# A vision tower's embedding on one core: position rows added by TensorE, evictions shared with ScalarE, an 18-row product made full height

## The edit

- For the tiles that ScalarE evicts (all four of a group in groups 0 to 7, two of four in groups 8 to 15) TensorE first multiplies a unit matrix with `add_h` and `add_l`, the bias and position rows in two float16 parts (384 columns each), into the same bank; ScalarE then evicts with a plain scaling. VectorE evicts the other tiles as before.
- The 18-row product uses all 128 rows of `es`; the weights `w_of` are four copies of `w_x` with the rows of the other groups set to zero.
- The power chain is dealt out over eight groups rather than five, and the tap products move from groups 5 to 10 to groups 8 to 13.
- `h` and the small statistics tiles have three buffers rather than two; GpSimd's four small operations a group become two, and two small ones go to VectorE. The first fold and the first low rows stand ahead of the preparation of `w_lo`; the unit matrix is loaded at the start.

```diff
+XG = C * GT
+EARLY, FEW = 8, 2
+NH = 3
...
+def by_act(g):
+
+    return GI if g < EARLY else FEW
+
+
+def evictions(g, m):
+
+    a = sum(by_act(n) for n in range(g))
+    if m >= GI - by_act(g):
+        return "h_act", a + m - (GI - by_act(g)) + 1
+    return "h_dve", GI * g - a + m + 1
+
+
+def all_evictions(g):
+
+    a = sum(by_act(n) for n in range(g + 1))
+    return (("h_act", a), ("h_dve", GI * (g + 1) - a))
...
-        half = spare[:, 0:4 * C * GT // 2 + 4 * GT // 2].bitcast(F16)
-        xh = [half[:, i * C * GT:(i + 1) * C * GT].rearrange("p (c t) -> p c t", c=C) for i in range(2)]
-        xl = [half[:, i * C * GT:(i + 1) * C * GT].rearrange("p (c t) -> p c t", c=C) for i in (2, 3)]
-        eh = [half[:, (4 * C + i) * GT:(4 * C + i + 1) * GT] for i in range(2)]
-        es = [half[:, (4 * C + i) * GT:(4 * C + i + 1) * GT] for i in (2, 3)]
+        half = spare[:, 0:4 * XG // 2].bitcast(F16)
+        xh, xl = ([half[:, i * XG:(i + 1) * XG].rearrange("p (c t) -> p c t", c=C) for i in n] for n in ((0, 1), (2, 3)))
+        eh = sb("eh", [ROWS, GT], F16)
+        esb = sb("esb", [ROWS, 2, GT], F16)
+        es = [esb[:, i] for i in range(2)]
+        add_h = sb("add_h", [HALF, 2 * D], F16)
+        add_l = sb("add_l", [HALF, 2 * D], F16)
         add = sb("add", [HALF, 2, D])
         pos = sb("pos", [HALF, 2, D])
-        at = 4 * C * GT // 2 + 4 * GT // 2
+        at = 4 * XG // 2
         size = GI * 2 * D
         h = [spare[0:HALF, at + i * size:at + (i + 1) * size].rearrange("p (m k d) -> p m k d", m=GI, k=2)
-             for i in range(2)]
+             for i in range(NH)]
...
-        KG, NK = 5, NCG // GI
+        KG, NK = 8, NCG // GI
...
+            act.dma_start(ident[:], io["ident"][:]).then_inc(s["loaded_c"], 16)
...
+            def evict(g):
+                i = g % NH
+                if g >= NH:
+                    act.wait_ge(s[f"h_out{i}"], 32 * (g // NH))
+                    act.wait_ge(s["u_ready"], g - NH + 1)
+                    act.wait_ge(s["stats_ready"], g - NH + 1)
+                for m in range(GI - by_act(g), GI):
+                    act.wait_ge(s["tokens_ready"], GI * g + m + 1)
+                    nc.scalar.mul(h[i][:, m].rearrange("p k d -> p (k d)"), ps[0:HALF, GI * (g % 2) + m, 0:2 * D],
+                                  1.0 / SCALE).then_inc(s["h_act"], 1)
 
             def store(g):
-                act.wait_ge(s["h_ready"], GI * (g + 1))
+                for name, count in all_evictions(g):
+                    if count:
+                        act.wait_ge(s[name], count)
...
+            rest_high(0)
+            act.wait_ge(s["w_ready"], 1)
+            for j in range(QG):
+                last = nc.scalar.mul(w_of[:, j], w_x[:], signs[:, 2 + j:3 + j])
+            last.then_inc(s["whi_ready"], 1)
             for step in range(NG + 3):
-                if step < NG and step % QG == 0:
+                if 0 < step < NG and step % QG == 0:
                     rest_high(step // QG)
                 if step < NG:
                     split(step)
+                if 0 <= step - 3 < NG:
+                    normal(step - 3)
+                if 0 <= step - 1 < NG:
+                    evict(step - 1)
...
             def rstd(g):
-                i = g % 2
-                pool.wait_ge(s["mv_ready"], g + 1)
-                if g >= 1:
-                    pool.wait_ge(s["rs_ready"], g)
-                nc.gpsimd.tensor_tensor(ve[:], mv[i][:, :, 1:2], eps[:], ALU.add).then_inc(s["ve_ready"], 1)
+                i = g % NH
                 pool.wait_ge(s["ve_ready"], g + 1)
-                if g >= 2:
-                    pool.wait_ge(s["u_ready"], g - 1)
-                nc.gpsimd.tensor_tensor(rs[i][:], ve[:], mhalf[:], ALU.pow).then_inc(s["rs_ready"], 1)
+                if g >= NH:
+                    pool.wait_ge(s["u_ready"], g - NH + 1)
+                nc.gpsimd.tensor_tensor(rs[i][:], ve[i][:], mhalf[:], ALU.pow).then_inc(s["rs_ready"], 1)
                 pool.wait_ge(s["rs_ready"], g + 1)
-                if g >= 1:
-                    pool.wait_ge(s["nb_ready"], g)
-                nc.gpsimd.tensor_tensor(mr[:], mv[i][:, :, 0:1], rs[i][:], ALU.mult).then_inc(s["mr_ready"], 1)
-                pool.wait_ge(s["mr_ready"], g + 1)
-                nc.gpsimd.tensor_tensor(nb[i][:], none[:], mr[:], ALU.subtract).then_inc(s["nb_ready"], 1)
+                nc.gpsimd.tensor_tensor(nb[i][:], nm[i][:], rs[i][:], ALU.mult).then_inc(s["nb_ready"], 1)
...
-                p = slice(RQ * j, RQ * j + NX)
                 if g == 0:
                     pe.wait_ge(s["w_ready"], 1)
+                    pe.wait_ge(s["whi_ready"], 2)
                 pe.wait_ge(s["xl_ready"], C * g + C)
                 pe.wait_ge(s["es_ready"], g // QG + 1)
                 for m in range(GI):
                     bank = GI * i + m
                     if g >= 2:
-                        pe.wait_ge(s["h_ready"], GI * (g - 2) + m + 1)
+                        name, count = evictions(g - 2, m)
+                        pe.wait_ge(s[name], count)
                     if m == 0 and KG <= g - 2 < KG + NK:
                         pe.wait_ge(s["kf_ready"], g - 1 - KG)
                     if m == 0 and g == KG:
                         pe.wait_ge(s["powers_ready"], 1)
+                    first = m < GI - by_act(g)
+                    if not first:
+                        for part in (add_h, add_l):
+                            nc.tensor.matmul(ps[0:HALF, bank, 0:2 * D], ident[0:HALF, 0:HALF], part[:], start=(part is add_h),
+                                             stop=False, skip_group_check=True)
                     for k in range(2):
                         out = ps[0:HALF, bank, k * D:(k + 1) * D]
                         t = slice((2 * m + k) * HALF, (2 * m + k + 1) * HALF)
                         for c in range(C):
-                            nc.tensor.matmul(out, xh[i][:, c, t], w_hi[:, c], start=(c == 0), stop=False)
-                            nc.tensor.matmul(out, xh[i][:, c, t], w_lo[:, c], start=False, stop=False)
-                            nc.tensor.matmul(out, xl[i][:, c, t], w_hi[:, c], start=False, stop=False)
-                        last = nc.tensor.matmul(out, es[g // QG % 2][p, t], w_x[p], start=False, stop=True)
+                            nc.tensor.matmul(out, xh[i][:, c, t], w_hi[:, c], start=(first and c == 0 and k == 0), stop=False,
+                                             skip_group_check=True)
+                            nc.tensor.matmul(out, xh[i][:, c, t], w_lo[:, c], start=False, stop=False, skip_group_check=True)
+                            nc.tensor.matmul(out, xl[i][:, c, t], w_hi[:, c], start=False, stop=False, skip_group_check=True)
+                        last = nc.tensor.matmul(out, es[g // QG % 2][:, t], w_of[:, j], start=False, stop=True,
+                                                skip_group_check=True)
...
                     cmul(t1, v, p)
-                    for _ in range(4):
+                    for _ in range(2):
+                        twice(t1, t1)
+                if at == 1:
+                    for _ in range(2):
                         twice(t1, t1)
                     coefficients()
-                if at == 1:
+                if at == 2:
                     twice(t2, t1)
                     twice(t4, t2)
                     twice(t8, t4)
+                if at == 3:
                     both(ta, t8, t4)
                     both(t14, ta, t2)
                     step(nc.vector.tensor_scalar(t14[:, 1], t14[:, 1], -1.0, None, ALU.mult))
-                if at == 2:
                     nc.vector.memset(zq[:, 0, 0], 1.0)
                     nc.vector.memset(zq[:, 1, 0], 0.0)
                     for m, t in ((1, t1), (2, t2), (4, t4), (8, t8)):
                         power(zq, m, t)
+                if at == 4:
                     raised(zq, 3, zq[:, :, 2], 1, 1)
                     raised(zq, 5, zq[:, :, 4], 1, 3)
                     raised(zq, 9, zq[:, :, 8], 1, 5)
-                if at == 3:
+                if at == 5:
                     power(tb.unsqueeze(2), 0, t14)
                     raised(zp, 1, tb, 0, 1)
                     twice(t1, t14)
                     power(tb.unsqueeze(2), 0, t1)
                     raised(zp, 2, tb, 0, 2)
+                if at == 6:
                     twice(t2, t1)
                     power(tb.unsqueeze(2), 0, t2)
                     raised(zp, 4, tb, 0, 4)
-                if at == 4:
+                if at == 7:
                     twice(t4, t2)
                     power(tb.unsqueeze(2), 0, t4)
                     raised(zp, 8, tb, 0, 7)
...
             def finish(g):
-                i = g % 2
-                if g >= 2:
-                    dve.wait_ge(s[f"h_out{i}"], 32 * (g // 2))
-                    dve.wait_ge(s["u_ready"], g - 1)
-                for m in range(GI):
+                i = g % NH
+                if g >= NH and by_act(g) < GI:
```

(94 more changed lines are left out.)

13 lines of the change are left out of this document (4 added, 9 removed).

## What the kernel has to compute

```python
# tokens: 64 images x 196 patches of 16x16 pixels x 3 channels, embedding 192
xf = jnp.fft.rfft2(xp, norm='ortho').real * freq_weight_h[:, None] * freq_weight_w[None, :]
x_proj = xf.reshape(B, N, C * P * PW) @ proj_w.T + proj_b
h = jnp.concatenate([cls, x_proj], axis=1) + position_embeddings   # (64, 197, 192)
# long convolution with a kernel K made of exponentials (order 64)
K = einsum('dn,dnl->dl', coef, exp(dA * ell))
h = h + causal_convolution(layernorm(h), K)
# feed forward: 2 of 8 experts routed, a shared expert, mixed by a sigmoid
h = h + ffn(layernorm(h))
```

## Baseline

| measure | before |
|---|---|
| median of 3 runs (lowest to highest) | 1267.43 us (1255.71 to 1270.66) |
| profiled execution: its own time, its span | 1259.9 us, 1258.1 us |
| PE, DVE, ACT, POOL busy over the span | 84%, 75%, 47%, 58% |
| first and last embedding matmul (line 451) | 36.3 us, 238.9 us |
| first issue of a Toeplitz load | 228.6 us |
| first product of the mix (line 718) | 250.4 us |
| its first Toeplitz tile of the second half, its last product | 279.8 us, 319.4 us |

### Its profile

How to read it: one execution, slowest core, us unless ns; L and a number is a source line. 1 busy time by engine, 2 the same in 40 slices (tenths; PEclk the granted TensorE clock), 3 DMA queues, 4 the chain that set the end, 5 groups by cost and what they waited for, 6 DMA issues and landing times. The chain is left out here.

```text
span 1258.1 us, 27635 instructions
## 1 busy us (share of the span) xinstructions
PE 1057.0 (84%) x8823; PEld 729.6 (58%) x8824; DVE 937.5 (75%) x2719; ACT 587.7 (47%) x1091; POOL 735.0 (58%) x762
## 2 busy tenths in 40 slices
PE   2655999696165999999999999699999999993997
PEld 2544777596133666566666666356666666661664
DVE  6999989532255898788878877478888888881887
ACT  1123656532253565555555554155555555551332
POOL 1345889400034778778777786137677677774643
PEclk9877899898688999999999999799999999995999
DMA  6453989898888554333333421634444444433997
GB/s 219 154 192 116 317 287 283 202 218 171 183 185 198 134 135 118 99 103 99 99 89 86 108 64 48 200 91 133 129 123 122 126 132 134 131 109 97 321 312 232
DMA packets 213274, 198.10 MB, mean 157 GB/s; under 512 B 69728, under 2 KB 192130, under 8 KB 212926
## 3 DMA queue, kind: packets, MB, share of 16 engines
q1 hardware_dynamic: 179048, 144.88, 41.6%
q0 software_dynamic: 19488, 39.17, 9.1%
q10 hardware_dynamic: 14646, 12.87, 4.5%
HBM read 123.58 MB, written 74.41 MB: 157 GB/s over the span
## 5 line engine op out<-in xcount | busy, mean ns | idle before, releaser
L1630 POOL DMA_INDIRECT parts<-unit_yu,unit_token x208 | 215.4, 1036 | 74.3 <-issue 74.0
L1193 POOL DMA_INDIRECT routed<-rows_w,slot x198 | 214.4, 1083 | 68.5 <-issue 68.5
L448 PE MATMUL ps<-w_hi,spare 128*98 128x192 f16 x384 | 106.6, 278 | 49.6 <-POOL spare L370 49.6
L1043 PE MATMUL pso<-ffn_w_hi,hh 128*128 128x192 f16 x480 | 119.2, 248 | 34.4 <-DVE hl L1379 30.5
L1374 DVE SCALAR_TENSOR_TENSOR hf<-psu,sg 128x512 f32<-128x512 f32 x120 | 82.8, 690 | 70.2 <-PE psu L1028 43.5
L370 POOL TENSOR_TENSOR spare<-area,spare 128x784 f16<-128x784 f32 x48 | 89.6, 1894 | 74.7 <-ACT spare L317 74.7
L1116 ACT ACTIVATE sg<-psg 128x512 f32<-128x512 f32 x120 | 71.8, 599 | 125.6 <-PE psg L1028 125.6
L1043 PE MATMUL pso<-ffn_w_hi,hl 128*128 128x192 f16 x480 | 119.0, 248 | 0.0
L1043 PE MATMUL pso<-ffn_w_lo,hh 128*128 128x192 f16 x480 | 119.0, 248 | 0.0
L1028 PE MATMUL psg<-xt,ffn_w_hi 128*128 128x512 f16 x360 | 118.9, 385 | 0.0
L1028 PE MATMUL psu<-xt,ffn_w_hi 128*128 128x512 f16 x360 | 118.1, 383 | 0.0
(11 more groups left out here) (246 smaller groups left out, 3163.0 us busy)
## 6 DMA issues: line engine op xcount, KB each, us to landing
unit_xu<-routed SPq DMA_DIRECT2D x53, 392.0 KB
area<-in_xa_dram SPq DMA_DIRECT2D x48, 392.0 KB, 4.7
area<-in_xb_dram SPq DMA_DIRECT2D x48, 392.0 KB, 5.8
end_part<-parts SPq DMA_DIRECT2D x48, 384.0 KB, 5.7
resid<-spare ACTq DMA_DIRECT2D x32, 294.0 KB
hin<-resid SPq DMA_DIRECT2D x24, 384.0 KB
yin<-mixed SPq DMA_DIRECT2D x96, 96.0 KB
area<-taps SPq DMA_DIRECT2D x12, 600.2 KB
```

Source lines behind the costliest of these rows:

```text
L448: nc.tensor.matmul(out, xh[i][:, c, t], w_hi[:, c], start=(c == 0), stop=False)
L1043: last = nc.tensor.matmul(o, hx[m % 2][:, ts], wd[k][:, m], start=(a == 0 and m == 0 and t % 2 == 0), stop=(a == 2 and m == NSH - 1), skip ...
L1193: nc.gpsimd.indirect_dma_start(out=routed[:, :], out_offset=bass.IndirectOffsetOnAxis(ap=slot[q][:, k, t:t + 1], axis=0), in_=rows_w[q][:, ...
L1630: nc.gpsimd.indirect_dma_start(out=parts[:, :], out_offset=bass.IndirectOffsetOnAxis(ap=token[q][:, k:k + 1], axis=0), in_=y[q][:, k, :], ...
```

## Measured

The edit cost 0.81% of the run time.

The changed kernel took 1275.4 us at the median (1261.06 to 1285.73, 42 runs), the one before 1261.47 us (1255.71 to 1271.28, 42 runs). The ratio is 1.0081, with a 95% interval of 1.0064 to 1.0098: the change makes the kernel 0.8% slower, about 10 us. The ratio counts fast runs alone and leaves out the ten of the changed kernel's 42 that took over 1.5% more than its fastest, while the medians of all 42 lie 14 us apart. The profiled execution of the changed kernel took 1262.86 us (span 1260.7), which is among its fastest; a second profile of the same kernel, among the experiments, took 1269.91 us.

The account below looks back on a forecast made before the run. VectorE was taken to bound the embedding until about 130 us, TensorE from 140 us. A gain of 5 to 14 us at the mix's end, 10 in the sum, taken from between 1259.9 and 1267.43 us, gave 1253 us, range 1239 to 1267.

Parts of the forecast that it names:

- the 2 us of my sum: Embedding, TensorE: 18-row products cost some 0.25 us more than full-height ones; with 8 in a group, 2 us back.
- Early groups: Embedding: VectorE loses 48 of 64 evictions, 26 us; fold 7 ends near 121 us, the chain near 134.
- The unit-matrix products at 0.33 us a tile: TensorE, embedding: two products of 384 columns add 1.3 us in an early group, 0.65 in a late one.
- Late groups at 9 to 10 us: Later embedding groups run at 9 to 10 us; the last embedding product ends near 222 us rather than 239.
- The Toeplitz loads "still near 228 us": Between embedding and mix: taps three groups later, 16 us from the last to the first load, so start near 228 us.
- The sum: Whole kernel: 5 to 14 us gained at the mix's end, 10 in the sum, the rest of the kernel the same.
- The way to the other side that I named: Late groups: load contention holds their old pace, taps come 10 us later, the mix starts behind them; about 1274 us.
- full clock in the late groups: Embedding from 140 us on: TensorE busy 30.00 of 30 us at full clock, as profiled before the change.

## Afterwards

### Why the prediction was wrong

I forecast 1253 us, a gain of 10, in a range of 1239 to 1267. It took 1275.4, and the ratio to the kernel before is 1.0081: slower by 0.8%, about 10 us.

**The main cause.** ScalarE's evictions, which the change added, stand in ScalarE's queue ahead of the copy of the convolution's taps, and the next group of TensorE needs that copy. The embedding works through 16 groups of images, numbered from 0, and in six of them, the tap groups, TensorE also makes the taps. In each tap group TensorE finished, ScalarE evicted, issued two stores and copied the taps, and only then did TensorE go on: 10.2 us of waits in the trace, 11.9 us a group where TensorE has 10.2 us of work. With nothing but the copy moved ahead of the evictions, the waits went, a group took 10.2 us, the convolution that follows the embedding (the mix) started at 247.7 us instead of 258.3, and the ratio to the kernel before fell from 1.0081 to 1.0017 (0.9996 to 1.0039). With ScalarE's evictions and the unit-matrix products left out altogether it fell to 0.9926 (0.9903 to 0.9949), 20 us below the change. So this part of the change costs about 1.5%, of which 0.6% is the order alone.

**What the change gains.** The full-height product put alone into the kernel before gave 0.9891 (0.9826 to 0.9955). I had read from the trace that each 18-row product costs TensorE 0.25 us more than one of full height. That holds where a product of 128 rows follows; where a tap product follows, it is 0.12 us, so that a group with taps gained 1.55 us and not the 2 us of my sum. With the 18-row product put back into the changed kernel the gaps of 0.17 and 0.33 us came back, a tap group took 13.5 us instead of 11.9, and the mix started 12 us later. The Trainium skill, "TensorEngine Tiling (Array Packing)", Key Properties, states that changing the tiling mode drains TensorE, which would fit a product of 18 rows among products of 128; the traces show the gaps and that they go with the full height, not what happens inside.

**The steps one by one.**

- Early groups: I put the end of VectorE's folds (its sums of the pixels) of group 7 near 121 us; it was 124.0. I put the end of VectorE's chain of small products, from which the taps are made, near 134; it was 137.9. Group 8 started at 146.2 instead of 162.6. The time held to 3 or 4 us, but not what I built it on. I had counted on the 26 us of evictions that VectorE loses; with all evictions back on VectorE group 8 started at 148.7, only 2.5 us later, and with the chain in five parts and the taps in groups 5 to 10 it started at 162.5. The folds, which I had left at 1348 ns, took 988.
- The unit-matrix products at 0.33 us a tile: 0.36 measured. This held.
- Late groups at 9 to 10 us, "near what TensorE, VectorE and the loads allow": this is the step that failed. I compared the busy time of each engine and never walked the order of ScalarE's queue against what TensorE's next group waits for. TensorE's own work in a tap group was 10.2 us, a little more than I gave; the cycle was 11.9, and all engines had idle time in it.
- The Toeplitz loads "still near 228 us": they started at 241.0, since the last copy of taps came at 228.6 and the way from there took 12.4 us. I had counted on that copy near 212 us and on a way of 16 us. In the kernel before, the 16 us run from the sending of the tap rows at 212.4, which stood in the queue behind the last pixel loads; its last copy had come at 201.7. So the copy was nearly 17 us later than I had it, mainly by the step above, and the way 4 us shorter. It put the start of the mix behind that of the kernel before (258.3 against 250.4) although the last embedding product came 2.5 us earlier.
- The sum then had the wrong sign: I had the mix end 5 to 14 us earlier, and it ended 7.3 us later in the profile; the kernel is 10 us slower instead of 10 faster.
- The way to the other side that I named (taps 10 us late, mix behind them, 1274 us) came in as to the path: the tap rows were sent at 229.2 us instead of 212.4, and the mix stood behind them. The cause was another: I had put it down to contention of the loads, but the DMA share of the window from 200 to 230 us was 0.40, and the move of one copy took most of the loss away. That its time fits so well is luck: the tap rows came 16.8 us later where I had said 10, and in the profile the mix started only 7.9 us later.

**The clock.** My sum had full clock in the late groups. In one profile it held; in a second of the same kernel TensorE went to half clock (1.2 of 2.4 GHz) for 3.4 us at a time, at 170.0, 183.7, 197.3 and 211.0 us, each time 0.7 to 1.2 us behind the end of a wait of 1.7 to 1.8 us; these four groups took 13.5 us, and the mix started at 262.3. By the Trainium skill, "TensorE: Matmul & The Clock Gate", Part 1, throttled is the default state and activity releases it; the traces agree so far as these drops came in groups with a wait ahead of them, and none came between 148.3 and 226.8 us with the copy moved ahead, when TensorE had no wait up to the end of the embedding at 222.7. They also show that such waits do not always bring a drop: the first profile has the same six waits and none. The times of the runs point the same way. Over the 44 executions of the changed kernel the time falls by 1.3 us for each 0.001 of the mean granted clock, over the ten with the copy moved ahead by 0.3 us; their standard deviations are 6.0 and 2.8 us. So the first profile, at 1262.9 us one of the fastest executions, shows less of the loss than most. How often the drops come, and what they cost on average, was not measured.

**What stays open.** Of the 20 us that ScalarE's evictions cost, the order of the copy explains 8. The other 11 are not settled. Between the kernel with the copy moved ahead and the one without ScalarE's evictions, the start of the mix differs by only 3.3 us. The mix took 74.9 us in one and 69.4 in the other. From 250 to 270 us the first moved 216 GB/s at a granted clock of 0.84, the second 252 GB/s at 1.00. Whether the products, the order of stores, the placing of buffers or the clock is behind this was not tried. The chain over eight groups and the later taps, taken back together in the changed kernel, gave 1.0037 (1.0016 to 1.0058) against 1.0081, so they cost some 0.4%, although they start group 8 16 us earlier; that profile does not show where, since its mix started at 261.4. The third buffer, the operations moved from GpSimd to VectorE and the earlier first fold were not tried by themselves.

### What to carry to other kernels

Before work is given to an engine with time to spare, write down its queue in order and mark which entry of it the bottleneck waits for: a wait placed ahead of such an entry makes the bottleneck wait for its own last product. 20 us of busy time in 30 on ScalarE said nothing of that; the row of the waits that has TensorE waiting for ScalarE's copy did. And split a change of several parts: here one of them alone was worth more than 1%, and the rest turned it into a loss.

### What the runs showed of the hardware that I had not expected

- A float16 product of 18 rows between products of 128 rows cost 0.25 us beyond the 0.08 us of a full one, and 0.12 us beyond it where a float32 tap product of 64 rows followed. At full height it cost 0.08. With 104 of the first and 24 of the second kind, that is 29 us of TensorE, an estimate at full clock.
- The granted clock fell to half for 3.4 us, four times between 170 and 215 us, in one execution of the changed kernel, and stayed full there in another with the same waits of 1.7 us between groups.
- A VectorE instruction of 98 x 8 elements (line 656) took 3.90 us at 151.75 in the changed kernel, and 0.17 us at 164.06. GpSimd was forming its float16 rests both times. GpSimd's power operation (line 427) on 98 x 8 elements took 4.06 us at 146.38 and 1.63 us at 170.07. What stretched the two was not tried.
